# A four-layer gated attention and mixture-of-experts model: routing from raw tokens, late tiles placed by TensorE, loads and tables moved

**Trace summary.** How to read it: one execution, slowest core, us unless ns; L and a number is a source line. 1 busy time by engine, 2 the same in 40 slices (tenths; PEclk the granted TensorE clock), 3 DMA queues, 4 the chain that set the end, 5 groups by cost and what they waited for, 6 DMA issues and landing times. The chain is left out here.

```text
span 796.0 us, 15381 instructions
## 1 busy us (share of the span) xinstructions
PE 656.6 (82%) x5370; PEld 552.8 (69%) x5370; DVE 398.6 (50%) x1082; ACT 310.2 (39%) x864; POOL 237.3 (30%) x278
## 2 busy tenths in 40 slices
PE   6688788798899999996898799933966999887871
PEld 4457676477889999996578789931634777677751
DVE  5466447664644444425784634444744344255433
ACT  1278131593034534531482155611721244413530
POOL 2035001043145444224001166615300111014772
PEclk9999999999789999998996999975988599999997
DMA  6990000000310001001660111120000000001123
GB/s 185 347 384 31 0 1 1 1 2 1 84 32 27 22 21 28 14 15 61 284 208 2 30 45 47 45 70 2 0 1 1 2 3 2 2 28 27 51 54 103
DMA packets 30158, 45.07 MB, mean 57 GB/s; under 512 B 5586, under 2 KB 18530, under 8 KB 29826
## 3 DMA queue, kind: packets, MB, share of 16 engines
q1 hardware_dynamic: 25666, 35.02, 13.1%
q0 software_dynamic: 4416, 9.05, 4.2%
HBM read 37.44 MB, written 6.62 MB: 55 GB/s over the span
## 5 line engine op out<-in xcount | busy, mean ns | idle before, releaser
L1029 PE MATMUL experts_ps<-experts_act,experts_own 128*128 128x128 f32 x736 | 86.7, 276 | 0.0
L1029 PEld LDWEIGHTS experts_ps<-experts_act,experts_own 128*128 128x128 f32 x736 | 84.9, 194 | 0.0
L1076 ACT ACTIVATE experts_act<-experts_ps,experts_b 128x128 f32<-128x128 f32 x184 | 52.6, 369 | 74.3 <-PE experts_ps L1029 53.2
L1186 PE MATMUL gated_ps_in<-gated_slots_t,gated_own 128*128 128x128 f32 x552 | 70.9, 278 | 2.2 <-DVE gated_slots_t L1247 2.0
L1186 PEld LDWEIGHTS gated_ps_in<-gated_slots_t,gated_own 128*128 128x128 f32 x552 | 65.2, 192 | 4.5 <-DVE gated_slots_t L1247 3.3
L959 POOL DMA_INDIRECT gated_slots<-ffn_tokens,keep_ffn_token x46 | 44.5, 968 | 57.3 <-issue 43.3
L1106 DVE COPY experts_own<-experts_w 128x2048 f32 x23 | 28.4, 1233 | 59.0 <-PE experts_ps L1029 58.9
L959 POOL DMA_INDIRECT experts_slots<-ffn_tokens,keep_ffn_token x23 | 37.6, 1633 | 66.2 <-PE experts_ps L1010 45.9
L609 POOL TENSOR_TENSOR attention_e<-attention_e,core_inverse 128x1024 f32<-128x1024 f32 x16 | 31.5, 1969 | 83.5 <-DVE core_inverse L715 83.5
L950 POOL DMA_INDIRECT ffn_results<-gated_results,keep_ffn_row x46 | 45.4, 986 | 20.6 <-DVE gated_results L1258 13.6
L1221 ACT ACTIVATE gated_own<-experts_w_in 128x1024 f32 (+1 forms) x46 | 38.7, 843 | 30.9 <-PEq L792 24.1
(11 more groups left out here) (400 smaller groups left out, 1383.8 us busy)
## 6 DMA issues: line engine op xcount, KB each, us to landing
experts_w<-in_L_ffn_W SPq DMA_DIRECT2D x1, 8192.0 KB, 38.5
experts_w_in<-in_gated_in SPq DMA_DIRECT2D x1, 4096.0 KB, 12.2
combine_mine<-ffn_results SPq DMA_DIRECT2D x12, 256.0 KB, 3.4
experts_w<-in_L_ffn_W SPq DMA_DIRECT2D x1, 2048.0 KB, 11.2
experts_w_out<-in_gated_out SPq DMA_DIRECT2D x1, 2048.0 KB, 16.8
ffn_tokens<-route_xn SPq DMA_DIRECT2D x3, 512.0 KB, 3.2
experts_w_in<-in_L_ffn_gate_w SPq DMA_DIRECT2D x1, 1024.0 KB, 19.3
experts_w_in<-in_L_ffn_up_w SPq DMA_DIRECT2D x1, 1024.0 KB, 21.8
```

Source lines behind the costliest of these rows:

```text
L1029: mm = pe.matmul(ps_2[u][:, c * P:(c + 1) * P], own2[:, u, k, c * P:(c + 1) * P], act1[:, u, k, :], start=(k == 0), stop=(k == chunks - 1))
L1076: act.activation(to[:, u, c, :], source[u][:, c * P:(c + 1) * P], ACT.Gelu, bias=bias[:, bass.ds(e * chunks + c, 1)]).then_inc(done, 1)
L1186: mm = pe.matmul(ps_in[:, j % 2, c * P:(c + 1) * P], own[:, j % 2, c, :], slots_t[:, j % 2, :], start=True, stop=True)
```

**Starting point.**

| what | before |
|---|---|
| median of 3 runs | 797.42 us (791.1 to 798.68) |
| time of the profiled execution | 797.75 us |
| its span | 796.0 us |
| busy: PE / PEld / DVE / ACT / POOL | 656.6 / 552.8 / 398.6 / 310.2 / 237.3 us |
| mean granted TensorE clock | 0.922 of full speed |
| entry block of attention 0, until its core's first matmul | to 38.16 us |
| route 1 | from 191.8 us; first expert matmul at 220.81 us |
| route 2 | from 431.1 us; first expert matmul at 458.55 us |
| route 3 | from 701.6 us; first expert matmul at 727.85 us |
| third routed part's last scatter, end of span | 782.86 us, 796.0 us |

**Computes.**

```python
x = x + tanh(g_xattn[0]) * attention0(layernorm(x), ctx)       # 16 heads of 64
x = x + tanh(g_ffn[0]) * lora_ffn(layernorm(x))
x = x + tanh(g_xattn[1]) * attention1(layernorm(x), ctx)
x = x + tanh(g_ffn[1]) * experts1(layernorm(x))                # gelu MLPs, top 2 of 8, weight 1/2 each
x = x + tanh(g_xattn[2]) * attention2(layernorm(x), ctx)       # 16 heads of 8
x = x + tanh(g_ffn[2]) * experts2(layernorm(x))                # gated MLPs, width 512, top 2 of 8
x = x + tanh(g_xattn[3]) * attention3(layernorm(x), ctx)       # scores convolved by 3x3 kernels, causal
x = x + tanh(g_ffn[3]) * experts3(layernorm(x))                # gated MLPs, width 256, top 2 of 8

def gated_experts(h, router, gate, up, down):
    probs = softmax(h @ router.T)
    w, sel = top_k(probs, 2); w = w / w.sum(-1, keepdims=True)
    return sum over the two chosen e: w_e * ((silu(h @ gate[e]) * (h @ up[e])) @ down[e])
```

**Patch.** Routing: TensorE transposes raw x at once, and the router is multiplied by a centring matrix (identity minus 1/128), so that the logits need neither mean nor deviation; the deviation scales only the gap between the two best logits. ScalarE writes the normalised tokens. Ranks come from nine bf16 matmuls that accumulate over tiles in place of VectorE's prefix sums, and 16 idle matmuls at the head of the stage go. Tokens are numbered partition by partition, and the three routers are loaded once near the start.

In the two gated parts each token's weights are stored beside its row (130 words a row), and each result is weighted before it leaves. The last two tiles (`LATE`) are not scattered: two scatters of zeros go to their rows after the fourth gather, and TensorE adds their results to the right tokens by one-hot matrices, which VectorE makes ahead of the first tile. The read-back is issued from two queues.

The first experts' weights are loaded from the block of attention 0's core. The tables of the causal attention are made by GpSimd in attention 2's block, and by VectorE after the second routed part's tiles.

```diff
+            block.gpsimd(tables_ahead)
...
+LATE = 2
...
-                sp.dma_start(router_t[:], router).then_inc(sem["router_loaded"], 16)
-                sp.wait_ge(norm.xn_ready, NT)
-                sp.dma_start(routes.tokens.rearrange("(t p) d -> p t d", p=P), norm.xn[:])\
+                sp.wait_ge(sem["xn_ready"], NT)
+                sp.dma_start(routes.tokens[:, 0:D].rearrange("(p t) d -> p t d", p=P), xn[:])\
                     .then_inc(sem["tokens_stored"], 16)
                 if load_ahead:
                     load_ahead(sp)
-                sp.wait_ge(sem["tokens_stored"], 16)
+                if routes.late:
+                    sp.wait_ge(sem["weights_ready"], 2)
+                    sp.dma_start(routes.tokens[:, D:D + 2].rearrange("(p t) d -> p t d", p=P), routes.slot_weight[:])\
+                        .then_inc(sem["tokens_stored"], 16)
+                sp.wait_ge(sem["tokens_stored"], 32 if routes.late else 16)
 
             @block.gpsimd
             def _(pool):
-                norm.gpsimd(pool)
+                pool.tensor_scalar(centring[:], keep.identity[:], -1.0 / P, None, ALU.add).then_inc(sem["centring_made"], 1)
                 pool.memset(ones[:], 1.0).then_inc(sem["tables_set"], 1)
-                for n in range(2):
-                    pool.memset(run[n][:, 0:pad, :], 0.0).then_inc(sem["tables_set"], 1)
-                    pool.memset(ends[n][:, 0:pad], 0.0).then_inc(sem["tables_set"], 1)
-                pool.wait_ge(sem["tables_set"], 5)
+                pool.memset(lower[:], 1.0).then_inc(sem["tables_set"], 1)
+                pool.memset(any_chosen[:, NT, :], 0.0).then_inc(sem["tables_set"], 1)
+                rows.gpsimd(pool)
+                pool.wait_ge(rows.rstd_ready, 1)
+                pool.tensor_tensor(below_mean[:], rows.moments[:, :, 0], rows.rstd[:], ALU.mult)\
+                    .then_inc(sem["offset_made"], 1)
+                pool.wait_ge(sem["offset_made"], 1)
+                pool.tensor_scalar(below_mean[:], below_mean[:], -1.0, None, ALU.mult).then_inc(sem["offset_made"], 1)
+                pool.wait_ge(sem["tables_set"], 3)
                 pool.affine_select(out=before[:], in_=ones[:], compare_op=ALU.is_gt, fill=0.0, base=0,
                                    pattern=[[1, P]], channel_multiplier=-1).then_inc(sem["cut"], 1)
+                pool.affine_select(out=lower[:], in_=lower[:], compare_op=ALU.is_gt, fill=0.0, base=0,
+                                   pattern=[[1, EXPERTS], [-1, EXPERTS]], channel_multiplier=0).then_inc(sem["cut"], 1)
+                pool.tensor_copy(ones_bf[:], ones[:]).then_inc(sem["cut"], 1)
+                pool.wait_ge(sem["cut"], 3)
+                pool.tensor_copy(before_bf[:], before[:]).then_inc(sem["cut"], 1)
 
             @block.tensor
             def _(pe):
-                idle_matmuls(pe, keep, ps[:, 2], 16)
-                norm.tensor(pe)
-                pe.wait_ge(sem["router_loaded"], 16)
+                for t in range(NT):
+                    mm = pe.transpose(ps[:, t // 4, (t % 4) * P:(t % 4 + 1) * P], keep.x[:, t, :], keep.identity[:])
+                    if t % 4 == 3:
+                        mm.then_inc(sem["x_turned"], 1)
+                pe.wait_ge(keep.routers_loaded, 48)
+                pe.wait_ge(sem["centring_made"], 1)
+                pe.matmul(ps[:, 2, 0:EXPERTS], centring[:], router_t, start=True, stop=True).then_inc(sem["router_made"], 1)
+                pe.wait_ge(sem["router_kept"], 1)
                 for t in range(NT):
                     if t % 4 == 0:
-                        pe.wait_ge(norm.xt_ready, 1 + t // 4)
-                    mm = pe.matmul(ps[:, 3, t * EXPERTS:(t + 1) * EXPERTS], norm.xt[:, t, :], router_t[:],
-                                   start=True, stop=True)
+                        pe.wait_ge(sem["x_kept"], 1 + t // 4)
+                    mm = pe.matmul(ps[:, 3, t * EXPERTS:(t + 1) * EXPERTS], xt[:, t, :], router[:], start=True, stop=True)
                 mm.then_inc(sem["logits_made"], 1)
                 idle_matmuls(pe, keep, ps[:, 2], 10)
                 pe.wait_ge(sem["chosen_ready"], 1)
-                pe.wait_ge(sem["cut"], 1)
-                flat = any_chosen[:].rearrange("p t e -> p (t e)")
-                pe.matmul(ps[:, 4, 0:NT * EXPERTS], before[:], flat, start=True, stop=True)
-                pe.matmul(ps[:, 4, 256:256 + NT * EXPERTS], ones[:], flat, start=True, stop=True)\
-                    .then_inc(sem["counted"], 1)
+                pe.wait_ge(sem["cut"], 4)
+                chosen_before = ps[:, 4, 0:(NT + 1) * EXPERTS].rearrange("p (t e) -> p t e", e=EXPERTS)
+                pe.matmul(chosen_before[:], before_bf[:], any_chosen[:], start=True, stop=False, skip_group_check=True)
+                for t in range(NT):
+                    mm = pe.matmul(chosen_before[:, t + 1:, :], ones_bf[:],
+                                   any_chosen[:, t, None, :].to_broadcast([P, NT - t, EXPERTS]), start=False,
+                                   stop=(t == NT - 1), skip_group_check=True)
+                mm.then_inc(sem["counted"], 1)
                 idle_matmuls(pe, keep, ps[:, 2], 30)
-                pe.wait_ge(sem["order_ready"], 1)
                 for n in range(CHOSEN * NT):
+                    if n % NT == 0:
+                        pe.wait_ge(sem["order_ready"], 1 + n // NT)
                     mm = pe.matmul(ps[:, 5, 0:TILES], at_row[:, n, :], at_tile[:, n, :], start=(n == 0),
                                    stop=(n == CHOSEN * NT - 1))
                 mm.then_inc(sem["order_made"], 1)
 
             @block.scalar
             def _(act):
-                norm.scalar(act)
-                if weighted:
-                    act.wait_ge(sem["gap_ready"], 1)
-                    act.activation(grown[:], gap[:], ACT.Exp).then_inc(sem["exp_done"], 1)
+                for n in range(2):
+                    act.wait_ge(sem["x_turned"], n + 1)
+                    act.activation(xt[:, 4 * n:4 * n + 4, :].rearrange("p t k -> p (t k)"), ps[:, n], ACT.Copy)\
+                        .then_inc(sem["x_kept"], 1)
+                    if n == 0:
+                        act.wait_ge(sem["router_made"], 1)
+                        act.activation(router[:], ps[:, 2, 0:EXPERTS], ACT.Copy).then_inc(sem["router_kept"], 1)
+                act.wait_ge(sem["offset_made"], 2)
+                for t in range(NT):
+                    if weighted and t == NT // 2:
+                        act.wait_ge(sem["gap_ready"], 1)
+                        act.activation(grown[:], gap_scaled[:], ACT.Exp).then_inc(sem["exp_done"], 1)
+                    act.activation(xn[:, t, :], keep.x[:, t, :], ACT.Identity, bias=below_mean[:, t:t + 1],
+                                   scale=rows.rstd[:, t:t + 1]).then_inc(sem["xn_ready"], 1)
 
             @block.vector
             def _(dve):
-                norm.vector(dve)
+                rows.vector(dve)
                 steps = Tally(sem["steps"])
 
                 def then(instruction):
@@ -862,65 +901,68 @@
                     steps.add(dve.max_index(best_at[:, t, :], best[:, t, :], logits[:, t, :]))
                 steps.wait(dve)
                 if weighted:
-                    dve.tensor_tensor(gap[:], best[:, :, 1], best[:, :, 0], ALU.subtract).then_inc(sem["gap_ready"], 1)
+                    steps.add(dve.tensor_tensor(gap[:], best[:, :, 1], best[:, :, 0], ALU.subtract))
                 then(dve.tensor_copy(best_f[:], best_at[:, :, 0:CHOSEN].rearrange("p t k -> p k t")))
                 for k in range(CHOSEN):
                     steps.add(dve.tensor_tensor(chosen[:, k], keep.iota[:, None, 0:EXPERTS].to_broadcast([P, NT, EXPERTS]),
                                                 best_f[:, k, :, None].to_broadcast([P, NT, EXPERTS]), ALU.is_equal))
                 steps.wait(dve)
-                dve.tensor_tensor(any_chosen[:], chosen[:, 0], chosen[:, 1], ALU.add).then_inc(sem["chosen_ready"], 1)
+                dve.tensor_tensor(any_chosen[:, 0:NT, :], chosen[:, 0], chosen[:, 1], ALU.add).then_inc(sem["chosen_ready"], 1)
+                if weighted:
+                    dve.wait_ge(rows.rstd_ready, 1)
+                    dve.tensor_tensor(gap_scaled[:], gap[:], rows.rstd[:], ALU.mult).then_inc(sem["gap_ready"], 1)
 
                 if weighted:
                     dve.wait_ge(sem["exp_done"], 1)
                     then(dve.tensor_scalar(denominator[:], grown[:], 1.0, None, ALU.add))
-                    then(dve.reciprocal(gap[:], denominator[:]))
-                    then(dve.tensor_scalar(routes.weight[:, 0, :], gap[:], gate, None, ALU.mult))
+                    then(dve.reciprocal(gap_scaled[:], denominator[:]))
...
+                if routes.late:
+                    steps.wait(dve)
+                    dve.tensor_copy(routes.slot_weight[:, :, 0], routes.weight[:, 1, :]).then_inc(sem["weights_ready"], 1)
```

(238 more changed lines are left out.)

246 lines of the change are left out of this document (124 added, 122 removed).

**Predicted.** The prediction took the kernel as a chain of blocks, where a stage's time counts in full if every engine waits for it. Its terms, 5 + 16 + 4.5 - 2 + 3 - 1 = 25.5 us, gave about 772, shaded to 774 (764 to 786).

**Outcome.** The kernel now needs 4.2% less time.

The changed kernel takes 762.1 us (median; 757.3 to 763.6) against 793.4 us for the kernel before, measured again beside it (791.1 to 799.2). The ratio is 0.958 [0.955, 0.962]: 31 us faster by the medians, 33 by the ratio. The profiled execution took 762.8 us with a span of 761.0 us, where the kernel before had 797.75 and 796.0. TensorE's busy time fell only from 656.6 to 648.5 us; the rest of the gain is waiting that went.

A forecast was written before the change was run, and what follows sets the result against it.

The forecast's parts named there:

- the three routing stages: Routing: logits about 4 us sooner per stage, VectorE's ranking steps about 2 us less, weight steps 1 us back; together 16 us.
- the end of the second routed part: Second gated part's tail: without the last two scatters, read-back 4.2 us sooner; VectorE's table work takes 1 back; 3 us remain.
- the entry: Before attention 0: TensorE waits 6.30 us for a block holding the 8 MB load; loading in the next block saves about 5.
- the fourth attention: Attention 3's opening: without GpSimd's table work beside normalising, its keys start about 4.5 us sooner.
- the third attention: Attention 2's opening: the table work moved there slows it, perhaps by 2 us.
- third routed part: Last gated part: zero scatters replace the two dropped on a GpSimd issuing without pause; additional waits lose rather 1 us.
- The six terms predicted: Entry 5, routing 16, attention 3 4.5, attention 2 -2, second routed part 3, third -1; sum 25.5 us.
- The shading from 772 to 774: Whole kernel: the sum gave about 772 us, which the prediction raised to 774 us.

**Why the direction was right and the size too small.**

**The main cause.** The kernel became 31 us faster (ratio 0.958 [0.955, 0.962]) because the stretches between its large groups of matmuls, where all engines wait for one chain of steps, became shorter: by the two traces 12.6 us in the three routing stages, 7.05 at the end of the second routed part, 5.4 at the entry (the load of 8 MB issued one block later) and 4.7 at the head of the fourth attention (its tables made earlier), less 2.5 given back in the third attention, where GpSimd now makes them. Each was undone by itself in the changed kernel, and its stage grew by 13.3 us (routing of before), 8.8 (load put back), 5.2 (the last two tiles scattered again: 4.5 in the second routed part, 0.7 in the third), 3.9 (GpSimd's drain behind the last scatters taken out) and 2.5 net (tables back in the fourth attention). With any one of them undone the kernel took 766 to 778 us.

**The step that failed: the end of the second routed part was sized 3 us and measured 7.** The prediction had the read-back of the results begin 4.2 us sooner, because two scatters go, and 1 us come back for table work on VectorE. The 4.2 us are in the trace. From read-back to power (GpSimd's step that makes the deviations' reciprocals) the changed kernel did need 1.0 us more, but that the size fits is luck: with the tables put back where they were, so that VectorE makes none here, this stretch still took 11.33 us, against 11.52 in the changed kernel and 10.53 in the kernel before. What takes that time stays open. The prediction left out a third term, the change's own `pool.drain()` behind the last scatters. In the kernel before, GpSimd's drain at the block's exit took 5.54 us, from 538.6 to 544.2 us, beside a power of 1.67 us, and normalising waited for it. In the changed kernel GpSimd drains at 508.2 us, for 3.8 us beside the read-back, and the drain at the exit takes 1.78 us. With that line alone removed from the changed kernel the drain was 5.55 us long again and the stage 3.9 us longer; put alone into the kernel before, with the waits ahead of it, it took that kernel from 793 to 788.6 us (ratio 0.994 [0.990, 0.997]). The trace of the kernel before could have pointed to it: VectorE stood idle 8.31 us before normalising, and the power ended 6.5 us ahead of it.

The third routed part gains nothing from the early drain, because there the drain ran beside the read-back already: in the kernel before from 781.6 to 787.7 us of 796.0. With the drain alone put into that kernel this part took 68.04 us instead of 68.11. The first routed part still pays: in the changed kernel GpSimd's drain at its end lasts until 351.9 us, although the last scatter had been issued by 348.0, and TensorE waits 5.79 us for that block, as it did before. No run moved this drain (columns: line, engine, operation; shortest, median and longest duration in ns; first and last start in us):

```profile
L1051 POOLq DRAIN  x1: 5027/5027/5027, 346.8 to 346.8; - x1
```

**Routing was sized 16 us and gave 12.6.** The prediction had the logits 4 us sooner in each of the three stages, "even at the low clock", counted from the 9.3 us of the second stage. They came 3.8, 3.2 and 2.6 us sooner: 4.8, 6.05 and 6.05 us after the stage's start instead of 8.5, 9.2 and 8.6. That is 2.5 of the 3.4 us that routing lacks. In the second and the third stage the 16 logits matmuls took 3.58 us instead of 1.92, at a granted clock of 0.50; over the head of the second stage it was 0.76 before. With the routing of before put back, idle matmuls at the head included, they took 1.92 us again in the second stage, at 0.79 over its head. That it is the idle matmuls alone, no run separates. Behind the logits the three stages fell by 2.2, 0.9 and 0.1 us, where 2, 1 and 1 were counted. Here are the changed kernel's stretches of the second stage, split just after the logits (columns: stretch, length, busy time and count of TensorE, weight loads, VectorE, ScalarE, GpSimd, granted clock, DMA share, GB/s):

```profile
419.50:426.00 6.50, 6.16 (x28) 6.09 (x29) 2.69 (x20) 2.81 (x7) 3.97 (x11) 0.50 0.00 0
426.00:442.80 16.80, 14.25 (x133) 13.94 (x131) 14.43 (x69) 5.14 (x9) 2.84 (x3) 0.93 0.21 41
```

**The entry, the two attentions and the third routed part were sized right.** The load's issue left the block that TensorE waits for: 5.4 us, predicted 5. Normalising in the fourth attention fell from 6.28 to 2.14 us and its head by 4.7 us, predicted 4.5; in the third attention it rose from 2.14 to 6.37 us and the stage by 2.5, predicted 2. With the tables put back, both moved back. The Trainium skill (SBUF — State Buffer, section "Who interferes with whom") says that a VectorE `tensor_scalar` in a mode that uses two ports and a GpSimd instruction lock each other out, whichever starts second waiting for the whole of the other. These traces agree: with the tables in the fourth attention one tile's normalising, 0.34 us at its shortest, took 2.70 us where GpSimd's 2.60 us memset ran. In the third routed part, keeping the last two tiles back gained nothing, as predicted (68.11 us before, 68.38 after). The prediction's reason, two scatters of zeros in the place of the two left out on a GpSimd that issues 0.30 us apart, fits, but no run tried it by itself; with all tiles scattered again this part was 0.7 us longer.

**What the sum did not hold: the clock in stages that the change doesn't touch.** The six terms predicted come to 27.0 us in the traces, against 25.5. The other 8.0 us lie elsewhere, 5.2 of them in the fourth attention after its first score matmul, with the same code and the same 1302 matmuls. Both kernels' whole stretch, then stretches of 12 us from its first part, kernel before (columns as above):

```profile
594.04:701.60 107.56, 91.74 (x1302) 66.41 (x1301) 42.70 (x77) 36.79 (x57) 10.83 (x24) 0.89 0.01 2
...
594.04:606.04 12.00, 5.25 (x105) 3.62 (x104) 7.81 (x10) 0.72 (x2) 1.32 (x3) 1.00 0.00 1
606.04:618.04 12.00, 10.66 (x88) 7.19 (x90) 3.00 (x6) 3.36 (x5) 1.33 (x3) 0.66 0.00 1
618.04:630.04 12.00, 11.83 (x117) 8.75 (x114) 3.34 (x5) 3.79 (x5) 1.32 (x3) 0.50 0.00 1
630.04:642.04 12.00, 11.49 (x177) 8.23 (x175) 3.97 (x7) 2.92 (x4) 0.00 (x0) 0.84 0.01 3
```

The changed kernel:

```profile
566.64:669.01 102.37, 87.21 (x1302) 62.35 (x1301) 42.75 (x77) 36.76 (x57) 10.86 (x24) 0.91 0.01 2
...
566.64:578.64 12.00, 7.23 (x105) 4.51 (x104) 6.53 (x8) 0.71 (x2) 1.32 (x3) 0.72 0.00 1
578.64:590.64 12.00, 9.87 (x76) 6.14 (x76) 4.08 (x8) 2.19 (x3) 0.00 (x0) 0.57 0.00 0
590.64:602.64 12.00, 11.29 (x203) 8.54 (x205) 5.75 (x8) 5.24 (x9) 2.69 (x6) 1.00 0.01 3
```

The time at the lower level (0.50 is 1.2 of 2.4 GHz) falls on matmuls that fill TensorE in the kernel before, and in the changed one partly on the first 12 us, where TensorE has waits anyway: the same 105 matmuls fit there at 0.72 (7.23 us busy) as at 1.00 (5.25). There is also less of it: worked out from the granted clocks of the rows shown, some 24 us before and 17 after. Over the traces of the two kernels and of the six trials this stage took between 102.3 and 107.6 us, at 107.6 with the tables put back, with all tiles scattered again and with only the drain moved. So 5 us of the profiled pair's 35 go with when, and for how long, TensorE runs at the lower level. Whether the change makes the shorter case likelier stays open, and so does the exact share of each part in the medians, whose intervals span several microseconds.

**How the 12 us between the forecast of 774 and the 762 measured come together.** The starting point gives 4: the time predicted was counted down from 797.4 us, and the same kernel measured again had a median of 793.4. The shading from 772 to 774 gives 2. The terms of the sum give only 1.5 together, and that is luck: the end of the second routed part gave 4 us more than its term, of which the drain is 3.8, and routing 3.4 us less. The rest, some 4 us by subtraction, lies in stretches for which the prediction had no term. The profiled pair shows 8.0 us there, but this pair is 35.0 us apart where the medians are 31.3.

**What to carry to other kernels.**

Where all engines wait at a block's end, look at what closes the block, queue by queue: a drain or the issue of a large DMA can outlast the last arithmetic by 4 to 6 us, and moving either to where it overlaps something takes a few lines. Read a diff's waits, drains and issues as terms of the sum, with the same care as its arithmetic. Before adding up stages from one pair of traces, compare a stage that the change doesn't touch: a difference there, 5 us here, is not to be credited to the change.

**What the runs showed of the hardware.**

- GpSimd's drain took 5.54 us at a block's exit that came 12 us after its last indirect DMA had been issued, and 1.78 us, about the power beside it, when GpSimd had drained once behind those DMAs (3.8 us). With the waits for the DMAs alone, without that drain, it took 5.55 us again: the cost did not go with waiting, it was paid at whichever drain came first. At the blocks of the changed kernel in which GpSimd had issued no indirect DMA its drain took at most 2.0 us.
- The issue of one 8 MB load held its queue for 11.5 to 13.4 us. The block it stood in stayed open until the issue was over: the next matmul came at 38.16 us with the issue's end at 37.71, and at 41.63 with the end at 41.19.
- GpSimd's memsets tripled VectorE's normalising of eight tiles (2.14 us to between 6.3 and 6.5) in whichever attention they ran.
- The same code of 1302 matmuls took 102.4 or 107.6 us, with a granted clock of 0.91 or 0.89 over the stage.
